# First attention of a two-layer block: masked placement of the queries, eight key copies, and later loads

### What is the reference?

```python
def attn(x):                                     # layer 0, NH = 16, DK = 8, MRP = 64
    idx = clip(key - query, -64, 64) + 64
    rk, rv = embK[idx], embV[idx]                # query x key x 8
    q, k, v = (proj(W, b) for W, b in ...)       # batch, head, token, 8
    logits = einsum('bhqd,bhkd->bhqk', q, k) + einsum('bhqd,qkd->bhqk', q, rk)
    w = softmax(logits)
    out = einsum('bhqk,bhkd->bhqd', w, v) + einsum('bhqk,qkd->bhqd', w, rv)
    return merge_heads(out) @ Wo.T + bo

mod = (silu(L0_c) @ L0_wmod).reshape(8, 6, 1, -1)  # sa, ca, ga, sb, cb, gb; ga and gb bounded away from 0
x = x + ga * attn(layernorm(x) * (1 + ca) + sa)
x = x + gb * moe(layernorm(x) * (1 + cb) + sb)
# ... layer 1: the same with L1_wmod, a causal attention and an FP4 feed-forward
```

### Which lines change?

- `Qr` is no longer filled by 32 DMAs per batch. One DMA brings the query rows, repeated over the partitions of their dimension, into `q_rows`, and a product with a 0/1 mask `own_query` writes all of `Qr`: eight products on VectorE for batch 0, two on GpSimd for each later batch. The clearing of `Qr` goes.
- The keys are copied eight times instead of four, so the band of the table product is 96 to 160 columns instead of 128 to 192; GpSimd adds edges to ten pieces instead of four.
- The product with V and the one with the relative value slice become one, with a two-part moving operand of 64 + 64 columns (before: 64 and 32).
- The load of the rest of x, of most AdaLN weights, of the value table, of the layer 1 feed-forward weights and of later tables is issued in the second block; three tables for the keys have a semaphore of their own, and `EK` arrives ready-made.
- The AdaLN rows are computed in pieces at units 6 to 14 of batch 0 instead of ahead of it, and spread over the partitions by DMA at the end of batch 0.

```diff
-            sp.dma_start(wmod[:, 0, :], t["L0_wmod"]).then_inc(w_in[0], 16)
+            sp.dma_start(wmod[:, 0, 0:2 * P], t["L0_wmod"][:, 0:2 * P]).then_inc(w_in[0], 16)
...
-            sp.dma_start(wmod[:, 1, :], t["L1_wmod"]).then_inc(w_in[1], 16)
-            sp.dma_start(X[:, TB:, :], x[:, TB:, :]).then_inc(tab["other_x_in"], 16)
-            for dst, src in other:
-                sp.dma_start(dst, src).then_inc(tab["other_tables_in"], 16)
+            for dst, src in near_keys:
+                sp.dma_start(dst, src).then_inc(tab["key_tables_in"], 16)
...
-            dve.memset(tab["Qr"][:], 0.0).then_inc(tab["qr_clear"], 1)
...
-        keys = sb("keys", [P, 2, 4, S])
+        keys = sb("keys", [P, 2, NG, S])
...
-        FIRST_BLOCK = (0, 0, 64, 128)
-        LAST_BLOCK = (128, 192, S, S)
+        FIRST_BLOCK = [max(0, QB * JG * g - MRP) for g in range(NG)]
+        LAST_BLOCK = [min(S, QB * JG * (g + 1) + MRP) for g in range(NG)]
...
-        def put_queries(eng, par, s):
-            src = q_dram.ap()[par].rearrange("(j q) (d s h) -> q d s j h", q=QB, d=DH, s=2)
-            for q in range(QB):
-                eng.dma_start(Qr[(QB - 1 - q) * DH:(QB - q) * DH, par, s, :, q, :], src[q, :, s, :, :]).then_inc(qr_in[s], 16)
+        ROWS_AT = (6, 8, 10, 12, 14)
+
+        def place(eng, par, s, js):
+            n = js.stop - js.start
+            return eng.tensor_tensor(Qr[:, par, s, js, :, :],
+                                     q_rows[:, js, HG * s:HG * s + HG].unsqueeze(2).broadcast_to([P, n, QB, HG]),
+                                     own_query[:].unsqueeze(1).unsqueeze(3).broadcast_to([P, n, QB, HG]), ALU.mult)
...
+                sp.dma_start(q_rows[:], q_dram.ap()[par].rearrange("(j q) (d n) -> (q d) j n", q=QB, d=DH)).then_inc(rows_in, 16)
...
+            sp.dma_start(tab["wmod"][:, 0, 2 * P:], t["L0_wmod"][:, 2 * P:]).then_inc(tab["wmod_in"][0], 16)
+            sp.dma_start(tab["wmod"][:, 1, :], t["L1_wmod"]).then_inc(tab["wmod_in"][1], 16)
+            sp.dma_start(X[:, TB:, :], t["x"].rearrange("(t p) d -> p t d", p=P)[:, TB:, :]).then_inc(tab["other_x_in"], 16)
             store_queries(0, 0)
-            place_queries(0, 0, 0)
-            spread_rows()
+            load_query_rows(0, 0)
+            load_other_tables()
             clear_expert_inputs()
...
-                                  keys[rows, par, j // 4, :], start=(jj == 0), stop=False, skip_group_check=True)
+                                  keys[rows, par, j // JG, :], start=(jj == 0), stop=False, skip_group_check=True)
...
-                            pairs = [(VF if far else V)[:, par, c, 64 * s:64 * s + 64]]
-                            if not far:
-                                pairs.append(VT[:, rv_at:rv_at + QT * DH])
-                            for vals, at in zip(pairs, (0, 64)):
-                                mm = pe.matmul(O_bank[u % 2][rows, jj * P + at:jj * P + at + (QT * DH if at else 64)],
-                                               pT[:, u % 2, jj, c, rows], vals,
-                                               start=(n == 0 and at == 0), stop=(n == 1), skip_group_check=True)
+                            out = O_bank[u % 2][rows, jj * P:jj * P + 64 + (0 if far else 64)]
+                            if far:
+                                vals = VF[:, par, c, 64 * s:64 * s + 64]
+                            else:
+                                v_at = V_AT + (par * TB + c) * P + 64 * s
+                                vals = bass.AP(VT, v_at, [[VT_LEN, P], [rv_at - v_at, 2], [1, 64]])
+                                out = out.rearrange("p (k d) -> p k d", k=2)
+                            mm = pe.matmul(out, pT[:, u % 2, jj, c, rows], vals,
+                                           start=(n == 0), stop=(n == 1), skip_group_check=True)
...
+            def modulation(n):
+                if n == 0:
+                    for layer in range(2):
+                        pe.wait_ge(tab["wmod_in"][layer], 16 * (2 - layer))
+                    pe.wait_ge(a_free, 7)
+                    mod_columns(pe, tab, A_bank, 1).then_inc(rows_full, 1)
+                else:
+                    pe.wait_ge(rows_step, n)
+                    mod_row_half(pe, tab, A_bank, (n - 1) // 2, (n - 1) % 2).then_inc(rows_full, 1)
...
-            pe.wait_ge(tab["wmod_in"][1], 16)
-            mod_columns(pe, tab, banks, 1)
-            mod_rows(pe, tab, banks).then_inc(rows_full, 1)
-            pe.wait_ge(rows_step, 6)
-            pe.wait_ge(*other_in)
             every_batch(pe, batch)
...
+            def place_queries(b, par, s):
+                if s == 0:
+                    pool.wait_ge(rows_in, 16 * b + 16)
+                place(pool, par, s, slice(0, NJ)).then_inc(placed, 1)
...
-                    act.activation(keys[:, par, :, :], A_bank[:, S:2 * S].unsqueeze(1).broadcast_to([P, 4, S]),
+                    act.activation(keys[:, par, :, :], A_bank[:, S:2 * S].unsqueeze(1).broadcast_to([P, NG, S]),
                                    ACT.Identity, bias=bk[:]).then_inc(k_ready, 1)
...
-            bound_gates()
+            dve.wait_ge(rows_in, 16)
+            for n in range(0, NJ, 4):
+                for s in range(2):
+                    place(dve, 0, s, slice(n, n + 4)).then_inc(placed_first, 1)
```

More of the change, by code:

```diff
@@ L30 @@
 NQ = 4
+NG = 8
+JG = NJ // NG
 QT = QB // NQ
@@ L206, in rel_tables @@
         "scT": sb("scT", [P, 2, B]), "wmod": sb("wmod", [P, 2, 6 * P]),
-        "Qr": sb("Qr", [P, 2, 2, NJ, QB, HG]),
-        **{k: ctx.enter_context(nc.semaphore(k)) for k in ("first_x_in", "other_x_in", "first_tables_in", "other_tables_in", "qr_clear")},
+        "own_query": sb("own_query", [P, QB]),
+        **{k: ctx.enter_context(nc.semaphore(k)) for k in ("first_x_in", "other_x_in", "first_tables_in", "key_tables_in", "other_tables_in")},
         "wmod_in": [ctx.enter_context(nc.semaphore(f"wmod_in{layer}")) for layer in range(2)],
@@ L227, in setup @@
         silu_done, modT_done = sem("silu_done"), sem("modT_done")
-        cleared = sem("w_raw_cleared")
         zeros = mem["zeros"]
         block = ctx.enter_context(nc.Block())
-        first, other = setup_tables(t, tab, rt)
+        first, near_keys, other = setup_tables(t, tab, rt)
         @block.sync
@@ L255, in _ @@
             act.activation(scT[:], cT[:], ACT.Silu).then_inc(silu_done, 1)
[L256 to L266, removed]
         @block.tensor
@@ L271, in _ @@
             pe.wait_ge(w_in[0], 16)
[L272 removed]
+            mod_columns(pe, tab, banks[4], 0).then_inc(modT_done, 1)
         @block.vector
         def _(dve):
[L276 to L277 removed]
+            dve.memset(raw[:], 0.0)
+            dve.memset(mem["slot"][:], 0)
             dve.wait_ge(modT_done, 1)
[L279 to L280 removed]
+            copy_mod_columns(dve, mem, banks[4], 0)
 def setup_tables(t, tab, rt):
@@ L289, in setup_tables @@
     first.append((tab["rows"]["bqd"][:], over("bqd")))
[L290 to L293, removed]
+    first += [(tab[k][:], t[k]) for k in ("head_mask", "own_query")]
+    near_keys = [(tab[k][:], t[k]) for k in ("EK", "pick")] + [(tab["v_edge"][:], over("v_edge"))]
+    other = [(tab["WrT"][:], t["WrT"])]
     other += [(tab["W"]["WoT"][:], t["WoT"]), (tab["cols"]["bv"][:], t["bv"].unsqueeze(1))]
@@ L296, in setup_tables, with mod_columns, mod_row_half, copy_mod_columns @@
     other += [(rt[k][:], t[k]) for k in ("order", "spare", "before", "all_ones")]
-    return first, other
-def mod_columns(pe, tab, banks, layer):
+    return first, near_keys, other
+def mod_columns(pe, tab, bank, layer):
     for n, part in enumerate((1, 0)):
-        k = 2 * layer + n
-        mm = pe.matmul(banks[4][:, k * B:(k + 1) * B], tab["wmod"][:, layer, part * P:(part + 1) * P],
+        mm = pe.matmul(bank[:, n * B:(n + 1) * B], tab["wmod"][:, layer, part * P:(part + 1) * P],
                        tab["scT"][:, layer, :], start=True, stop=True)
     return mm
[L309 to L317, removed]
+def mod_row_half(pe, tab, bank, layer, half):
+    return pe.matmul(bank[0:B, 0:3 * P], tab["scT"][:, layer, :],
+                     tab["wmod"][:, layer, half * 3 * P:(half + 1) * 3 * P], start=True, stop=True)
+def copy_mod_columns(dve, mem, bank, layer):
     modT, k = mem["modT"], 2 * layer
-    step(dve.tensor_scalar(modT[:, k, :], banks[4][:, k * B:(k + 1) * B], 1.0, None, ALU.add))
-    step(dve.tensor_copy(modT[:, k + 1, :], banks[4][:, (k + 1) * B:(k + 2) * B]))
+    dve.tensor_scalar(modT[:, k, :], bank[:, 0:B], 1.0, None, ALU.add)
+    return dve.tensor_copy(modT[:, k + 1, :], bank[:, B:2 * B])
 def attention_rel(nc, t, mem, tab, rt, banks):
@@ L358, in attention_rel @@
         Qc = sb("Qc", [P, NJ, QB, HG])
-        Qr = tab["Qr"]
+        Qr = sb("Qr", [P, 2, 2, NJ, QB, HG])
+        q_rows = sb("q_rows", [P, NJ, 2 * HG])
+        own_query = tab["own_query"]
         negmax = sb("negmax", [P, 4, 2])
@@ L378, in attention_rel @@
         A_bank = banks[7]
```

(99 more changed lines are left out.)

6 lines of the change are left out of this document (3 added, 3 removed).

### Where does the old version spend its time?

The page is one execution under the profiler, slowest core; times in us unless marked ns, Lnnn a source line. Parts: engine busy times, 40 slices in busy tenths (PEclk is TensorE's granted clock), DMA queues, the critical chain, the costliest instruction groups (busy, mean ns, idle before and its releaser), DMA issues. The chain is left out here.

```text
span 974.2 us, 29346 instructions
## 1 busy us (share of the span) xinstructions
PE 763.8 (78%) x11771; PEld 550.3 (56%) x11771; DVE 566.6 (58%) x1357; ACT 431.4 (44%) x1114; POOL 281.6 (29%) x368
## 2 busy tenths in 40 slices
PE   0499989889897989898418999926887877788845
PEld 0278867678785867686316777713443444444423
DVE  3278565646556565667632332324556878877676
ACT  0156635444453535544103332313875755664511
POOL 0211102011111102101740000044787776554610
PEclk9899989989797989989558999965898988987876
DMA  7271101101010101100236332213422112200000
GB/s 224 36 273 13 18 9 16 12 9 19 6 18 8 18 9 16 12 8 13 57 101 136 95 118 62 70 33 115 108 80 71 59 36 67 71 7 6 7 6 11
DMA packets 113761, 50.04 MB, mean 51 GB/s; under 512 B 77432, under 2 KB 107128, under 8 KB 112904
## 3 DMA queue, kind: packets, MB, share of 16 engines
q1 hardware_dynamic: 102960, 38.69, 16.4%
q10 hardware_dynamic: 8624, 5.33, 1.8%
q0 software_dynamic: 2048, 4.20, 1.5%
HBM read 34.52 MB, written 13.66 MB: 49 GB/s over the span
## 5 line engine op out<-in xcount | busy, mean ns | idle before, releaser
L717 ACT ACTIVATE probs<-bank,negmax 128x256 f32<-128x256 f32 x256 | 118.9, 473 | 81.7 <-DVE negmax L800 74.8
L561 PE MATMUL bank<-VT,pT 128*32 128x64 f32 (+1 forms) x7168 | 124.9, 219 | 2.7 <-DVE om L808 2.6
L1890 DVE TENSOR_REDUCE L_negmax<-bank 128x2 f32<-128x512 f32 x128 | 88.0, 691 | 66.1 <-PE bank L1485 63.5
L724 ACT ACTIVATE pT<-bank 128x512 f32<-128x512 f32 x128 | 76.5, 598 | 104.6 <-PE bank L538 104.5
L561 PEld LDWEIGHTS bank<-VT,pT 128*32 128x32 f32 x7168 | 106.8, 114 | 26.7 <-issue 25.4
L800 DVE TENSOR_REDUCE negmax<-bank 128x2 f32<-128x512 f32 x128 | 87.6, 685 | 47.9 <-PE bank L528 47.4
L1682 POOL TENSOR_TENSOR L_pT_masked<-L_pT,causal 128x512 f32<-128x512 f32 x64 | 84.3, 1320 | 44.5 <-ACT L_pT L1802 44.4
L528 PE MATMUL bank<-EK,Qr 128*128 128x128 f32 (+1 forms) x512 | 93.6, 330 | 0.0
L528 PEld LDWEIGHTS bank<-EK,Qr 128*128 128x128 f32 x512 | 77.4, 205 | 23.7 <-issue 23.7
L522 PE MATMUL bank<-keys,Qc 64*128 64x256 f32 x512 | 80.1, 436 | 12.2 <-DMA Qr<-queries_dram 6.7
L538 PE MATMUL bank<-ident,probs 128*128 128x128 f32 x512 | 85.3, 293 | 4.1 <-ACT pT L724 4.1
(11 more groups left out here) (238 smaller groups left out, 1263.9 us busy)
## 6 DMA issues: line engine op xcount, KB each, us to landing
Q<-qk_parts_dram SPq DMA_DIRECT2D x15, 288.0 KB
K<-qk_parts_dram SPq DMA_DIRECT2D x45, 96.0 KB
G<-mod_rows_dram SPq DMA_DIRECT2D x2, 2048.0 KB, 10.5
W_sb<-in_W12T SPq DMA_DIRECT2D x8, 512.0 KB, 4.6
Qr<-queries_dram SPq DMA_DIRECT2D x240, 4.0 KB
qk_parts_dram<-qk_parts SPq DMA_DIRECT2D x8, 384.0 KB, 2.7
expert_in<-zeros SPq DMA_DIRECT2D x8, 320.0 KB, 14.8
xe<-expert_in SPq DMA_DIRECT2D x8, 320.0 KB, 3.3
```

Of the source, the lines that this page charges most:

```text
L561: mm = pe.matmul(O_bank[u % 2][rows, jj * P + at:jj * P + at + (QT * DH if at else 64)], pT[:, u % 2, jj, c, rows], vals, start=(n == 0 an ...
L717: a = act.activation(probs[:, u % 4, jj, :], S_bank[u % 4][:, jj * S:(jj + 1) * S], ACT.Exp, bias=negmax[:, u % 4, jj:jj + 1], accum_out=s ...
L724: act.activation(pT[:, u % 2, :, :, :], PT_bank[:].rearrange("p (j c n) -> p j c n", j=2, c=2), ACT.Identity).then_inc(pT_ready, 1)
L1890: dve.tensor_reduce(negmax[:, i // MG % 2, :, i % MG], S_bank[i % NS][:].rearrange("p (c n) -> p c n", c=TB), AX.X, ALU.max, negate=True). ...
```

### What were the times without the change?

| what | us |
|---|---|
| median of 3 runs | 975.06 |
| lowest, highest | 972.76, 975.39 |
| time of the profiled execution | 975.95 |
| its span | 974.2 |

### What happened to the run time?

Faster: a run takes 1.1% less time than it did.

The changed kernel takes 963.43 us (median of 4 runs, 961.52 to 964.77) against 975.22 us: a ratio of 0.9886, 95% interval 0.9868 to 0.9904, so 11.8 us faster. Its profiled execution has a span of 961.9 us.

| stage | before, us | after, us | difference |
|---|---|---|---|
| start to the first scores | 46.56 | 29.13 | -17.4 |
| batch 0, from there to GpSimd's `rstd` at the head of batch 1 | 47.70 | 56.69 | +9.0 |
| batches 1 to 7, to the last batch's first `route_rstd` (at 453.95 and 442.30 us) | 359.69 | 356.48 | -3.2 |
| the rest | 520.25 | 519.60 | -0.6 |

The account below looks back on a forecast made before the run. TensorE was taken to bound the eight batches, a chain of loads and a barrier the time ahead of them. From 975 us, 11 less at the start and 4 more in the batches gave 968 us, range 957 to 978.

Parts of the forecast that it names:

- the direction: For the whole kernel: faster by over 0.3% at 0.64, within 0.18, slower 0.18.
- The start: Ahead of the batches: second block at 11 to 12 us instead of 24.25, then 3 us more saved before first scores.
- The feared queueing behind x and the value table: Before the first scores: query transfer and two small products should end sooner, but queue behind these loads; 3 us more saved.
- GpSimd has room: In the batches: GpSimd was taken to have room for its work; no time was given for it.
- The moved rows: AdaLN row products, 4.46 us, only moved into batch 0, where TensorE is full; net about 11 us less.
- The joined product: Value product in the batches: 1.0 to 3.1 us more a batch, likely 1.6, so 13 us.
- The narrower table: Table product in the batches: bands drop 1,536 columns a batch, about 1.3 to 1.6 us, 12 us over eight.
- The key copy: ScalarE's key copy of 1.107 us doubles in the batches; TensorE waits behind it, 3 us allowed in all.

### Why the prediction held, and which of its steps missed

**The main cause.** The kernel is 11.8 us faster because its first scores begin 17.4 us earlier (29.13 against 46.56 us); 15.1 us of that is the barrier between setup and attention (9.16 against 24.25 us), which comes 0.4 us after the sync engine's last issue ahead of it and no longer stands behind the issues of late loads. With the rest of x, the layer 1 AdaLN weights and the later tables put back ahead of it, and all else kept, the barrier lay at 18.18 us, the first scores came 8.1 us later, and the kernel took 972.34 us, 0.9971 [0.9947, 0.9994] of the kernel before. So these loads are shown to account for 9.0 of the 15.1 us and for 8.9 of the 11.8 us of the medians; the other 6.1 went with the rest of what was moved (the value table, the feed-forward and most layer 0 AdaLN weights) and were not tested alone. In the changed kernel batch 0, from the first scores to the next batch, then gave 9.0 us back (56.7 against 47.7 us).

**The range and the direction.** 968 us was forecast, with 957 to 978, and faster; 963.43 was measured. The forecast sum was 11 us less ahead of and in batch 0 and 4 us more in the batches. Measured are 17.4 - 9.0 = 8.4 us less and, for batches 1 to 7, 3.2 us less. Both terms missed, by 2.6 and by 7 us, and in opposite directions; the second came out on the other side of nothing. That the total lies inside the range is in part luck.

**The start: right, and too small.** The barrier was forecast at 11 to 12 us and came at 9.16. The way from it to the first scores was to be 3 us shorter and was 2.3 us shorter: one load of the query rows and eight products on VectorE took the place of 32 small DMAs. The feared queueing behind x and the value table fits the store of the queries, which took 3.55 us until the next load (21.09 to 24.64) against 1.90 us before (35.33 to 37.23). With x and the later tables put back ahead of the barrier it took 2.63 us (30.11 to 32.74), so that they account for 0.9 of the 1.65 us.

**"GpSimd has room": the step that failed.** That GpSimd could take the placing of the queries at no cost was a step of the forecast. GpSimd was idle enough. But its two placing products of 3.7 and 3.8 us in batch 0 shut out VectorE, one VectorE instruction each. A masking step of the weight rounding, three instructions that should take 0.87 us, lasted 7.59 us (56.41 to 64.00): the first took 3.02 us and ended 0.2 us after the first placing product, the second took 3.87 us and ended 0.2 us after the second. TensorE then had nothing to multiply for 1.65 us. With the rounding moved elsewhere, VectorE's steps that read PSUM, and its reductions, ran beside the same GpSimd products at their usual 0.35, 0.50 and 0.68 us. The Trainium skill, SBUF — State Buffer, section "Who interferes with whom", says that VectorE and GpSimd share a pair of ports which one instruction locks as a whole, and that VectorE needs it for single-source SBUF steps in a two-port mode and for steps with two SBUF inputs against a GpSimd instruction that reads SBUF. The traces agree: the single-source step was held (7.59 us; that it ran in a two-port mode no row shows), a product of two SBUF operands too, where it met the placing (8.48 instead of 1.46 us), and the reads of PSUM were not. The lock is by instruction there too: VectorE got one instruction through between GpSimd's two, and GpSimd's second product grew to 4.02 us where that instruction was the product of two operands. In batches 1 to 7 no VectorE step grew like that: the normalisation step went from a mean of 0.48 to 0.64 us in 12 instructions, and the steps with more time kept theirs. With the rounding kept out of these units the masking step took 0.86 us, and batch 0 was 3.2 us shorter.

**The moved rows: the right price, in the wrong account.** The 4.46 us of AdaLN row products were booked as moved, and in batch 0 they take some 3.5 us of TensorE. But TensorE waits 8.6 us for the queries ahead of batch 0, so there they were nearly free: put back alone, they moved the first scores only from 29.13 to 29.50 us. Batch 0 did not gain by it in the profiled execution: it grew to 58.5 us, since GpSimd's products then met the product of two SBUF operands, which ended at 62.87 us, and TensorE waited 4.45 us and ran at half clock for 6 us behind it. That execution took 968.52 us; two of the four took 960 us and have no profile. With the rounding alone moved away from the placing, batch 0 took 53.5 us; with the rows moved out as well, 52.0 us, and the kernel 958.34 us, with an interval that overlaps the changed kernel's. So 4.7 of the 9.0 us given back are the block and the rows together. Of the 4.3 us left, TensorE was idle for 3.2 and busy for 1.0 (47.66 against 46.63 us); how much of the idle time comes from the key copy and how much from the bunched rounding was not separated.

**The joined product: overpriced.** 1.6 us more a batch was forecast for the value product in one piece, from its columns. Measured: 1.01 against 0.92 us in the eight units with four near pieces, and the same 0.80 us in the others, 0.7 us a batch. That half the weight loads and instructions hid most of the extra columns is the likely reason, and not shown. With two separate products the kernel was no faster (966.79 us).

**The narrower table: a little overpriced as well.** 1.3 to 1.6 us less a batch were forecast; 1.19 against 1.41 us in four pairs of units is 0.9 us, and from 128 to 96 columns next to nothing was won: 0.97 against 0.99 us.

**The key copy: underpriced.** ScalarE's copy of the keys went from 1.107 to 1.962 us, and TensorE's waits behind it from 2.8 to 7.9 us over six batches; 3 us in all were allowed.

**What stays open.** Those three terms make the batches about 4 us longer (7 x (0.7 - 0.9) + 5.1), as forecast (the three misses nearly cancel), and they were 3.2 us shorter. TensorE was idle 2.7 us longer there and busy 6.0 us less (320.64 against 326.60 us), so the difference lies in its speed: the mean granted clock there was 0.93 against 0.91, which is about 7 us of 327, give or take 3 us, as both figures are rounded. Kernels with the same code for these batches took 356.5 to 358.6 us in them, so that 2 of the 3.2 us are within what executions differ by. The clock falls to half behind TensorE's waits, for times that differ. In the kernel before a 3.3 us wait was followed by 11.3 us at 0.56; in the changed one, at the same place of batch 1, a 3.2 us wait by 3.7 us at 0.54:

```profile
134.80:138.10 3.30, 0.00 (x1) 0.00 (x0) 3.08 (x10) 1.51 (x5) 0.00 (x0) 0.96 0.00 0
138.10:149.40 11.30, 11.28 (x180) 9.18 (x180) 5.11 (x15) 4.80 (x16) 2.53 (x2) 0.56 0.01 2
```

```profile
125.60:128.80 3.20, 0.02 (x3) 0.00 (x0) 2.98 (x9) 1.48 (x5) 0.00 (x0) 1.00 0.02 5
128.80:132.50 3.70, 3.68 (x42) 3.12 (x42) 1.33 (x3) 2.69 (x10) 0.00 (x0) 0.54 0.00 0
```

No run shows which part of the change, if any, shortened these stretches. The kernel with four key copies had 0.96 in the same batches and was 7.3 us shorter there, in the fastest of its four executions.

### What carries over to other kernels?

A load that is issued ahead of a barrier costs its issue time, and more behind a large transfer (6.52 us for one small table here); move what is needed later behind the barrier. Before long products are given to an idle GpSimd, look at what VectorE does from SBUF in the same stretch: each VectorE instruction there was held to the end of one GpSimd instruction. Shorter pieces should make each hold shorter (not run here); VectorE steps that read PSUM were not held. When two suspects share a stretch, take them out together as well as alone: with one removed, the other met a worse step here. And compare the executions among themselves before a stage of one profile is read: here they differed by up to 13 us for one kernel.

### What did the runs show of the hardware that was not expected?

- A VectorE instruction that waited for GpSimd got in between two GpSimd instructions in a row: the first masking instruction ended at 59.43 us, after GpSimd's first product at 59.22, and the second was held by the next product, until 63.22 us. A step of several instructions is so held once for each GpSimd instruction (7.59 us for 0.87).
- 32-row products with 128 columns in 32 instructions took 1.01 us where 64 with 64 and 32 columns took 0.92; where half of the pieces have only 64 columns, 32 and 48 instructions took the same 0.80 us.
- A wait of 4.45 us was followed by 6 us of TensorE at half clock, one of 1.65 us by none (62 to 68 us, clock 1.00); waits of 3.2 and 3.3 us by 3.7 and 11.3 us.
